# New visiting orders on every engine in the chunked delta-rule stage of a hybrid layer

## What was changed

No instruction is added or taken away inside a step; the calls stand in another order on all four engines, and the places in the PSUM ring and the counts of the waits go with them. On TensorE the twelve visits of the inverse are now taken in six pairs of two chunks: y2 with y5, x3 with x6, y3 with y6 (with the products of the state between two of these), x1 with x4, y1 with y4, x2 with x5. Before they stood in eight runs. `project_out` moves to the step after (chunk g-3), `level_x(g, 2)` and the update of level 1 move into the chunk's own step, and GpSimd issues its scatters at other places between its own work. The drain after the last step is reordered in the same way (left out below).

```diff
 PLACES = tuple(range(16))
-KEYS, QUERIES, VALUES1_T, KEYS_T, VALUES0_T, EX_IN, PRODUCTS0, PRODUCTS1, QUERIES_T, VALUES1, EX_GATE, Z0, VALUES0, Z1, EX_UP, EX_DOWN = PLACES
+KEYS, QUERIES, KEYS_T, EX_IN, VALUES1_T, QUERIES_T, VALUES0_T, PRODUCTS0, PRODUCTS1, EX_GATE, VALUES1, VALUES0, EX_UP, Z1, Z0, EX_DOWN = PLACES
 VALUES_T = (VALUES0_T, VALUES1_T)
 UNIT_PLACES = (EX_IN, EX_GATE, EX_UP, EX_DOWN)
 ORDERS = dict(
-    filled=((KEYS, 0), (QUERIES, 0), (VALUES1_T, 1), (KEYS_T, 0), (VALUES0_T, 1), (EX_IN, 0), (PRODUCTS0, 0), (PRODUCTS1, 0), (QUERIES_T, 0), (VALUES1, 0),
-        (EX_GATE, 0), (Z0, 0), (VALUES0, 0), (Z1, 0), (EX_UP, 0), (EX_DOWN, 0)),
-    drained=((EX_DOWN, 1), (KEYS, 0), (QUERIES, 0), (VALUES1_T, 1), (KEYS_T, 0), (VALUES0_T, 1), (EX_IN, 0), (QUERIES_T, 0), (VALUES1, 0), (EX_GATE, 0), (Z0, 0),
-        (VALUES0, 0), (EX_UP, 0), (Z1, 0)),
-    inverse_mm=(("x2", 1), ("x6", 2), ("y6", 2), ("y2", 1), ("x3", 1), ("y3", 1), ("x4", 1), ("y4", 1), ("x5", 1), ("x1", 0), ("y1", 0), ("y5", 1)),
-    inverse_sb=((6, 2), (2, 1), (3, 1), (4, 1), (1, 0), (5, 1)),
-    inverse_d=((2, 1), (3, 1), (4, 1), (1, 0), (5, 1)),
+    filled=((KEYS, 0), (QUERIES, 0), (KEYS_T, 0), (EX_IN, 0), (VALUES1_T, 1), (QUERIES_T, 0), (VALUES0_T, 1), (PRODUCTS0, 0), (PRODUCTS1, 0), (EX_GATE, 0),
+        (VALUES1, 0), (VALUES0, 0), (EX_UP, 0), (Z1, 0), (Z0, 0), (EX_DOWN, 0)),
+    drained=((KEYS, 0), (QUERIES, 0), (KEYS_T, 0), (EX_IN, 0), (VALUES1_T, 1), (QUERIES_T, 0), (VALUES0_T, 1), (EX_GATE, 0), (VALUES1, 0), (VALUES0, 0), (EX_UP, 0),
+        (Z1, 0), (Z0, 0), (EX_DOWN, 0)),
+    inverse_mm=(("y2", 1), ("y5", 2), ("x3", 1), ("x6", 2), ("y3", 1), ("y6", 2), ("x1", 0), ("x4", 1), ("y1", 0), ("y4", 1), ("x2", 0), ("x5", 1)),
+    inverse_sb=((5, 2), (3, 1), (6, 2), (1, 0), (4, 1), (2, 0)),
+    inverse_d=((3, 1), (4, 1), (1, 0), (5, 1), (2, 0)),
 )
...
             def step(g):
                 project(g, 0)
                 if g >= 1:
-                    level_x(g - 1, 2)
+                    level_y(g - 1, 2)
+                if g >= 2:
+                    level5_y(g - 2)
+                project(g, 1)
+                if g >= 3:
+                    project_out(g - 3, (0, 1))
+                    project_out(g - 3, (2, 3))
+                turn_keys(g)
+                if g >= 1:
+                    level_x(g - 1, 3)
                 if g >= 2:
                     level6_x(g - 2)
                     queries_state(g - 2, 0)
-                project(g, 1)
+                    queries_state(g - 2, 1)
+                if g >= 1:
+                    level_y(g - 1, 3)
+                if g >= 2:
+                    level6_y(g - 2)
+                expert(g, EX_IN)
                 if g >= 1:
                     turn_values(g - 1, 1)
-                if g >= 2:
-                    level6_y(g - 2)
-                if g >= 1:
-                    level_y(g - 1, 2)
-                if g >= 2:
-                    queries_state(g - 2, 1)
-                turn_keys(g)
+                turn_queries(g)
                 if g >= 2:
                     solve(g - 2, 0)
                     solve(g - 2, 1)
                 if g >= 1:
-                    level_x(g - 1, 3)
+                    turn_values(g - 1, 0)
                 if g >= 2:
                     within(g - 2, 0)
-                if g >= 1:
-                    turn_values(g - 1, 0)
-                    level_y(g - 1, 3)
-                if g >= 2:
                     within(g - 2, 1)
-                expert(g, EX_IN)
                 products(g, 0)
                 products(g, 1)
+                if g >= 2:
+                    state_update(g - 2, 0)
+                expert(g, EX_GATE)
+                if g >= 2:
+                    state_update(g - 2, 1)
+                project(g, 3)
+                project(g, 2)
+                if g >= 1:
+                    keys_state(g - 1)
+                level_x(g, 1)
                 if g >= 1:
                     level_x(g - 1, 4)
-                if g >= 2:
-                    state_update(g - 2, 0)
-                turn_queries(g)
-                project(g, 3)
-                if g >= 2:
-                    state_update(g - 2, 1)
-                expert(g, EX_GATE)
+                level_y(g, 1)
                 if g >= 1:
                     level_y(g - 1, 4)
+                expert(g, EX_UP)
+                project_z(g, (2, 3))
                 project_z(g, (0, 1))
-                project(g, 2)
-                project_z(g, (2, 3))
                 if g >= 2:
                     turn_out(g - 2)
-                expert(g, EX_UP)
+                expert(g, EX_DOWN)
+                level_x(g, 2)
                 if g >= 1:
                     level5_x(g - 1)
-                level_x(g, 1)
-                if g >= 2:
-                    project_out(g - 2, (0, 1))
-                    project_out(g - 2, (2, 3))
-                if g >= 1:
-                    keys_state(g - 1)
-                expert(g, EX_DOWN)
-                level_y(g, 1)
-                if g >= 1:
-                    level5_y(g - 1)
...
             def step(g):
                 if g >= 1:
-                    expert(g - 1, EX_DOWN)
+                    silu(g - 1, 2)
+                if g >= 2:
+                    inverse_copy(g - 2, 5)
+                evacuate(g, 0)
                 if g >= 2:
                     level5(g - 2)
-                evacuate(g, 0)
                 if g >= 1:
-                    silu(g - 1, 2)
-                if g >= 2:
-                    inverse_copy(g - 2, 6)
-                if g >= 1:
-                    inverse_copy(g - 1, 2)
-                if g >= 2:
-                    queries(g - 2, 0)
+                    silu(g - 1, 3)
                 evacuate(g, 1)
                 silu(g, 0)
+                squares(g, 0)
+                if g >= 1:
+                    inverse_copy(g - 1, 3)
+                if g >= 2:
+                    inverse_copy(g - 2, 6)
+                keys_copy(g)
+                if g >= 2:
+                    queries(g - 2, 0)
+                    queries(g - 2, 1)
+                silu(g, 1)
+                expert(g, EX_IN)
                 if g >= 1:
                     values(g - 1, 1)
-                squares(g, 0)
                 if g >= 2:
                     w_copy(g - 2, 0)
-                keys_copy(g)
-                if g >= 2:
-                    w_copy(g - 2, 1)
-                if g >= 1:
-                    inverse_copy(g - 1, 3)
-                if g >= 2:
-                    queries(g - 2, 1)
-                silu(g, 1)
                 if g >= 1:
                     store_expert(g - 1)
-                    values(g - 1, 0)
-                expert(g, EX_IN)
-                if g >= 2:
-                    out_squares(g - 2, 0)
-                    out_squares(g - 2, 1)
+                if g >= 2:
+                    w_copy(g - 2, 1)
                 squares(g, 1)
                 if g >= 1:
-                    inverse_copy(g - 1, 4)
-                evacuate(g, 3)
+                    values(g - 1, 0)
+                if g >= 2:
+                    out_squares(g - 2, 0)
                 expert(g, EX_GATE)
                 compact(g)
-                silu_z(g, 0)
+                if g >= 2:
+                    out_squares(g - 2, 1)
+                evacuate(g, 3)
+                inverse_copy(g, 1)
+                if g >= 1:
+                    inverse_copy(g - 1, 4)
                 evacuate(g, 2)
-                if g >= 2:
-                    out_turned(g - 2, 0)
-                    out_turned(g - 2, 1)
                 expert(g, EX_UP)
-                inverse_copy(g, 1)
-                silu(g, 3)
+                if g >= 1:
+                    spread(g - 1)
                 silu_z(g, 1)
                 if g >= 1:
-                    inverse_copy(g - 1, 5)
-                    spread(g - 1)
                     halves(g - 1)
+                silu_z(g, 0)
+                expert(g, EX_DOWN)
+                if g >= 2:
+                    out_turned(g - 2, 0)
+                inverse_copy(g, 2)
+                if g >= 2:
+                    out_turned(g - 2, 1)
...
             def step(g):
+                conv(g, 0)
                 if g >= 1:
-                    history(g - 1, 0)
-                decays(g, 0)
-                if g >= 1:
-                    level(g - 1, 1)
+                    level(g - 1, 2)
                 if g >= 3:
                     gather_out(g - 3)
                 if g >= 2:
                     residual(g - 2, 0)
-                conv(g, 0)
+                conv(g, 1)
                 if g >= 2:
                     residual(g - 2, 1)
+                if g >= 1:
+                    history(g - 1, 1)
+                if g >= 2:
                     level6(g - 2)
-                if g >= 1:
-                    level(g - 1, 2)
-                    history(g - 1, 1)
-                conv(g, 1)
```

(204 more changed lines are left out.)

3 lines of the change are left out of this document (removed).

## The computation

```python
mixed = silu(conv4(hidden @ w_qkv))            # depthwise, 4 taps
q, k, v = split(mixed)                         # q, k l2-normalised
def step(Sm, inp):                             # for each token
    q_, k_, v_, g_, b_ = inp
    Sm = Sm * exp(g_)
    delta = (v_ - k_ @ Sm) * b_
    Sm = Sm + outer(k_, delta)
    return Sm, q_ @ Sm
o = o * silu(hidden @ w_z)
out = rmsnorm(o) * norm_w @ w_out
# beside it, per expert e (capacity 128 tokens):
y[e] = (silu(buf[e] @ w_gate[e]) * (buf[e] @ w_up[e])) @ w_down[e]
```

## The kernel as it stood

| | |
|---|---|
| median of three runs | 2968.33 us |
| profiled execution: own time, span | 2970.94 us, 2969.1 us |
| TensorE busy, weight loads | 2676.6 us (90%), 2268.5 us (76%) |
| VectorE, ScalarE, GpSimd busy | 2382.6 us (80%), 1828.5 us (62%), 1221.4 us (41%) |
| mean granted TensorE clock | 0.956 |

### Its profile

How to read it: one execution, slowest core, us unless ns; L and a number is a source line. 1 busy time by engine, 2 the same in 40 slices (tenths; PEclk the granted TensorE clock), 3 DMA queues, 4 the chain that set the end, 5 groups by cost and what they waited for, 6 DMA issues and landing times. The chain is left out here.

```text
span 2969.1 us, 122804 instructions
## 1 busy us (share of the span) xinstructions
PE 2676.6 (90%) x52271; PEld 2268.5 (76%) x52272; DVE 2382.6 (80%) x5006; ACT 1828.5 (62%) x5749; POOL 1221.4 (41%) x1048
## 2 busy tenths in 40 slices
PE   1578789999999999999999999999999999857898
PEld 1357668888888888888888888888888888734555
DVE  7557658888888888888888888888888888468896
ACT  1245446777777777777777777777777777511111
POOL 2456555343434343434343434343434343255520
PEclk7689889999999999999999999999999999978999
DMA  5211101111111111111111111111111111252321
GB/s 189 92 62 47 28 22 38 35 42 35 42 35 42 35 42 36 42 35 43 35 42 38 41 37 42 38 41 39 41 39 41 40 31 29 61 190 89 97 64 43
DMA packets 92834, 153.27 MB, mean 52 GB/s; under 512 B 16966, under 2 KB 60661, under 8 KB 91107
## 3 DMA queue, kind: packets, MB, share of 16 engines
q1 hardware_dynamic: 69491, 111.65, 13.2%
q0 software_dynamic: 12288, 24.19, 2.6%
q10 hardware_dynamic: 10512, 9.57, 0.9%
HBM read 114.38 MB, written 40.37 MB: 52 GB/s over the span
## 5 line engine op out<-in xcount | busy, mean ns | idle before, releaser
L1383 DVE SCALAR_TENSOR_TENSOR p_y<-p_xr,cw,p_y 128x512 f32<-128x512 f32 x768 | 650.9, 849 | 66.3 <-ACT p_y L1101 46.9
L740 PE MATMUL p_psF<-xnS,w_hl 128*128 128x512 f32 x1536 | 426.7, 413 | 23.1 <-PEq L628 11.1
L1655 POOL TENSOR_TENSOR p_Wr<-p_Ws,p_rho 128x512 f32<-128x512 f32 x96 | 135.3, 1430 | 645.6 <-ACT p_Ws L1198 645.6
L740 PEld LDWEIGHTS p_psF<-xnS,w_hl 128*128 128x128 f32 x1536 | 276.6, 193 | 83.1 <-DVE p_ATP L1427 16.8
L1637 POOL TENSOR_TENSOR p_E<-p_E,p_sj 128x512 f32<-128x512 f32 x128 | 157.8, 1251 | 293.1 <-DVE p_sj L1409 293.1
L800 PEld LDWEIGHTS p_psI<-p_Dc,p_M 32*32 32x32 f32 x16384 | 180.7, 106 | 103.4 <-issue 95.3
L800 PE MATMUL p_psI<-p_Dc,p_M 32*32 32x32 f32 x16384 | 216.4, 195 | 40.8 <-issue 36.3
L922 PE MATMUL p_psO<-p_wout,p_ont 128*128 128x256 f32 x1024 | 249.9, 399 | 1.2 <-ACT p_ont L1211 1.2
L1678 POOL TENSOR_TENSOR p_O<-p_OG,p_sm 128x512 f32<-128x512 f32 x128 | 131.3, 1048 | 241.0 <-DVE p_sm L58 241.0
L1098 ACT ACTIVATE p_xr<-p_psF 128x512 f32<-128x512 f32 x256 | 154.1, 602 | 121.4 <-PE p_psF L740 120.3
L810 PEld LDWEIGHTS p_psI<-p_Xs,p_DTc 32*32 32x32 f32 x16384 | 168.7, 105 | 77.5 <-issue 71.9
(11 more groups left out here) (322 smaller groups left out, 6676.0 us busy)
## 6 DMA issues: line engine op xcount, KB each, us to landing
p_ab<-decays SPq DMA_DIRECT2D x64, 512.0 KB
w_raw<-in_w_in SPq DMA_DIRECT2D x16, 768.0 KB, 4.7
p_wgu<-in_w_gu SPq DMA_DIRECT2D x60, 176.0 KB
expert_out<-p_ye ACTq DMA_DIRECT2D x73, 128.0 KB, 1.8
expert_in<-p_zero SPq DMA_DIRECT2D x16, 512.0 KB, 7.1
p_xe<-expert_in SPq DMA_DIRECT2D x60, 128.0 KB
p_wd<-in_w_down SPq DMA_DIRECT2D x60, 88.0 KB
p_wout<-in_w_out SPq DMA_DIRECT2D x16, 256.0 KB
```

The source lines that it names most:

```text
L740: m = pe.matmul(b4(psF[f % 2][:, :]), w_hl[:, wp, kt, ty * P:(ty + 1) * P], xnS[:, xp, kt, :].rearrange("p (b t) -> p b t", b=B)[:, :, c * ...
L1383: m = dve.scalar_tensor_tensor(y[:, ty, :, :], xr[:, ty, :, tap:tap + P], cw[:, ty, tap:tap + 1], y[:, ty, :, :], ALU.mult, ALU.add)
```

## Forecast, written ahead of the run

TensorE was taken to bound the kernel from about 500 to 2550 us; 20 (wait gone) + 20 (fewer entries) - 15 (new waits) = 25 us less, 2943 us, 8 in 10 between 2905 and 2980.

## On the chip

Change in run time: +7.8%.

The kernel after takes 3205.31 us (median), against 2975.02 us for the kernel before in the same runs: 1.0782 times as long, 95% interval 1.0755 to 1.0809. The profiled execution spans 3204.6 us, with the same 122804 instructions. One execution fell into a slow state, 4416.10 us at a mean granted clock of 0.551, and the ratio leaves it out.

What follows compares the result with a forecast made beforehand.

Steps and rivals of the forecast that it cites:

- TensorE bounds the steady stretch, so only its idle and its borders count: From about 500 to 2550 us, only TensorE's idle, about 12 us in 500, and losses between differently shaped matmuls can give time.
- Level 5's x visit no longer waits for VectorE, 20 us: On TensorE, its wait for VectorE's update of level 4, 9.8 us in 1000, should go: about 20 us over 2050 us.
- Eight runs of small visits become six: On TensorE, two fewer entries into small visits at 0.18 us each, 0.36 us a step, about 20 us over some 55 steps.
- New waits for ScalarE's copies, 15 us: Pairs leave ScalarE only about the partner visit's length to copy a result; some tenths of a us a step, say 15 us.
- VectorE, waiting for the moved output projection, might fall behind: Strongest opposing case: VectorE, 85% busy, stops TensorE about 0.8 us in each of 55 steps; some 2985 us; no separate chance.
- The scatters, 15 us of doubt: Before 500 us, scatters stand in front of other GpSimd work; nothing counted for them, 15 us of doubt either way.

## Looking back

### Why the prediction was wrong

The change was forecast to take 25 us off 2968 us, and the kernel became 230 us slower (3205 us against 2975 us in the same runs). The mechanism of the loss wasn't among the forecast's terms.

**Main cause.** The new order puts four visits of 32 x 32 matmuls, x1, x4, y1 and y4, in one run of 512 TensorE instructions, which would take some 2.5 us (two runs of 128 matmuls that did not stop took 1.27 and 1.28 us up to the next matmul). Instructions are loaded in packets of 256 (24576 added instructions brought 96 more packets), and two loads never start closer together than 3.2 us (worked out from the start times of the packets between 500 and 2500 us: shortest spacing 3.29 us in the kernel before, 3.23 us after). So inside the run the engine uses up a block before the next has come, and stops for some 2 us: 47.5 us of "issue" waits (nothing that the profile shows is awaited) on the y visits in 1000 us, in each of the 25 steps there, where the kernel before has 1.3 us. All 30 waits of this kind in that stretch stand at the border of a block of 256 instructions. In one step read closely, the granted clock is 1.00 ahead of the stops and has a mean of 0.66 in the 7 us behind them; over 25 steps the z projections that stand there took 4.16 us a step instead of 3.30. A step went from 36.8 to 40.3 us: 2.4 us are idle time of TensorE, and the rest is slower matmuls.

It was tested in both directions. With a little other work put between the x pair and the y pair, the kernel took 3113 us, 92 us less. With the same pairs joined again behind that work, and nothing else changed, it took 3248 us. And in the kernel before, 192 more small matmuls a step cost 433 us when they stood in one run and 283 us in three.

The Trainium skill, "Runtime: NRT & Kernel Launch", section "Instruction fetch mechanics", says that each engine is fed in 16 KiB blocks of 256 instructions and that the sequencer fetches the next block while it executes the current one; the trace agrees with the size (6.80 MB in 415 packets), and its packets start a median of 1.1 us after the first instruction of a block, so while one is executed. The section calls the cost of crossing a block mostly hidden; here it shows, about 2 us a step, and the measurement decides.

Point by point:

- *TensorE bounds the steady stretch, so only its idle and its borders count.* Right as a frame. What it left out is that the engine's supply of instructions is also a limit, and that the order of the work alone decides how often that limit is met: of TensorE's idle time after, 53.1 us in 1000 are such stops.
- *Level 5's x visit no longer waits for VectorE, 20 us.* Right: that wait is absent from the trace after.
- *Eight runs of small visits become six, so two fewer entries a step, 0.36 us, 20 us in all.* This is the step that failed. The order holds five runs, as the y pair of levels 1 and 4 stands directly behind their x pair, and the step priced adjacency as a saving alone. The entry itself kept its price (a turn to a small visit is still 0.53 us), but the run of 256 matmuls that replaced the borders stops for 1.9 us a step. What the saved borders are worth was not separated by a run.
- *New waits for ScalarE's copies, 15 us.* From 1500 to 2500 us they are not among TensorE's waits in the kernel after.
- *VectorE, waiting for the moved output projection, might fall behind and stop TensorE by 0.8 us a step, to 2985 us.* A wait of that size did come, 19.4 us in 25 steps, but by another way: VectorE does wait for the output projection (44.2 us in the same steps), and yet it has caught up before the first level of the inverse, which TensorE awaits, as it is idle there for ScalarE's compaction of the block products (12.9 us, in 24 steps). The sum of that rival also left out the forecast's own 15 us of new waits; with them it comes to some 3000 us. The wait is the smaller part of the loss. Moving the visits behind other work took it away and brought nothing, since a wait of 24.2 us for ScalarE's draining came up in its place; so what it costs alone stays open.
- *The scatters, 15 us of doubt.* The first step behind them starts 7.6 us later than before, within the doubt.

What stays open: with the pairs apart the kernel is still 137 us over the one before. Waits at the border of a block (about 1.1 us a step) and the wait for the first level (0.8 us) are seen there, but no run took both away. The 14.9 us lost behind the last projection, where the forecast had no term, no run explains.

### What to carry to other kernels

Here 128 small matmuls with a weight load each used up their 256 instructions in 1.3 us, while two loads of 256 were never under 3.2 us apart, so a run of them has a length that can be afforded. The kernel before, with at most 112 in a row, lost 8.0 us of 1000 to "issue" waits; with two runs of 128 a step it was 27.4 us, as some of them stopped, and a run of 256 stopped in every step, for 53.1 us. When visits are reordered, count the instructions per microsecond along the stream as well as the waits. An "issue" wait in the middle of one loop of matmuls, where no semaphore stands, with an instruction packet beside it, is the mark of it; a count of the engine's instructions from one such wait to the next, a multiple of 256 here, confirms it.

### What the runs showed of the hardware

- Blocks of 256 instructions: with 192 small matmuls a step added in one run, stops 128 matmul pairs apart, 3.72 and 2.17 us long in one step. In the four kernels run beside the two compared, and in the kernel after, 179 of 180 "issue" waits of TensorE from 1500 to 2500 us stand at the border of such a block.
- The spacing of two instruction loads was never under 3.2 us in the six kernels (3.23 to 3.33 us at the shortest between 500 and 2500 us), so a block that runs in 1.3 us is waited for.
- A stop of some 2 us was followed by several us at the lower level of the clock: a mean of 0.66 in the 7 us behind two stops, and z matmuls of up to 562 ns where 285 is the median. In 1000 us of the kernel after, each of 23 falls of the clock came behind a stop of 1.9 to 2.7 us.
